# Moving a mixing layer's row work and products into the slots of the expert layer before it

## The diff under test

The third layer's rows and mixing become a list of small stages for each chunk, and each stage is put into a slot. `rows_at(n)` puts the rows of chunk c into ten slots from n = 19 + 13 c on (19, 32, 45, 58). `MIX_FROM` puts the mixing of chunk c into eight slots from n = 35, 43, 58 and 66 on. The slots now run to n = 73, and there is no loop behind them. Buffers no longer used by the attention take the gate rows and the mixed values; the decays get a buffer of their own, PSUM banks 4 to 7 hold the products. The values are loaded from memory for each chunk straight into place, in pieces of 32 numbers. GpSimd makes every hidden tile (with ScalarE's extra +1 copy), and for chunks 0 to 2 it also scales and adds the mixed values; VectorE does so for chunk 3. The constants for the fourth layer move to slot 57.

```diff
-        LAST_SLOT = FIRST + STEPS + 4
+        MIX_FROM = (35, 43, 58, 66)
+        CONSTANTS_AT = STEPS + 3
+        LAST_SLOT = FIRST + MIX_FROM[CHUNKS - 1] + 8
-        DVE_HIDDEN = FIRST + 11
...
+        def rows_at(n):
+            c, i = divmod(n - (HT + 4 + DOWN_LAG), HT)
+            return (c, i) if 0 <= c < CHUNKS and i < 10 else (None, None)
+        def mixed_at(n):
+            for c in reversed(range(CHUNKS)):
+                if n >= MIX_FROM[c]:
+                    return c, n - MIX_FROM[c]
+            return None, None
...
     def fused_pool(pool):
             def step(s, n):
-                if 1 <= n <= DVE_HIDDEN:
+                if 1 <= n <= EXPERT_TILES:
                     hidden(n - 1)
...
+                if n == CONSTANTS_AT:
+                    slot_constants(pool)
+                c, m = mixed_at(n)
+                if m == 6:
+                    mix_root(c)
+                    if c < CHUNKS - 1:
+                        mix_add(c)
...
     def fused_dve(dve):
+            def running_rows(c):
+                R = chunk_rows(c)
+                dve.wait_ge(row_act, 2 * (c + 1))
...
+            def combine(c):
+                dve.wait_ge(dmat_taken, c + 1)
+                dve.wait_ge(qk_ps, 2 * c + 2)
...
+            def mix(n):
+                c, i = rows_at(n)
+                if i == 4:
+                    forget_rows(c)
+                if i == 6:
+                    running_rows(c)
+                if i == 9:
+                    copy_floor(c)
+                c, m = mixed_at(n)
+                if m == 2:
+                    combine(c)
+                if m == 4:
+                    divide_and_centre(c)
+                if m == 6:
+                    mix_variance(c)
+                if m == 7 and c == CHUNKS - 1:
+                    mix_add(c)
             def step(s, n):
                 finish(s, n)
                 attend(*divmod(s, SLOTS))
-                if DVE_HIDDEN + 2 <= n:
-                    if n - 2 < EXPERT_TILES:
-                        hidden(n - 2)
                 if 1 <= n <= EXPERT_TILES:
                     dve.wait_ge(z_ready, n)
                     weigh(n - 1)
                 if 0 <= n < EXPERT_TILES:
                     gated(n)
                 attend_late(*divmod(s, SLOTS))
+                mix(n)
...
     def fused_act(act):
-                if n >= DVE_HIDDEN:
-                    return
                 act.wait_ge(tanh_done, n + 1)
                 act.activation(hact[:, n % 2, :], hact[:, n % 2, :], ACT.Copy, bias=1.0).then_inc(act_ready, 1)
...
+            def mix(n):
+                c, i = rows_at(n)
+                if i == 1:
+                    copy_gates(c)
+                if i == 5:
+                    forget_rows(c)
+                if i == 7:
+                    floor_rows(c)
+                c, m = mixed_at(n)
+                if m == 1:
+                    decays(c)
+                if m == 5:
+                    squares(c)
...
     def spread_sp(sp):
+            def load_rows(c):
+                sp.wait_ge(gates_ready, c + 1)
+                for row, dst in ((0, ig_r), (GATE_ROW, fg_r)):
+                    sp.dma_start(dst[chunk_rows(c), :],
+                                 gates[row:row + NH, :].rearrange("h (b s) -> h b s", s=S)).then_inc(rows_in, 16)
+            def place_rows(c):
+                sp.wait_ge(g_ready, c + 1)
...
+            for n in range(MIX_FROM[CHUNKS - 1]):
                 if n < EXPERT_TILES:
...
+                c, i = rows_at(n)
+                if i == 3:
+                    load_rows(c)
+                if i == 7 and c > 0:
+                    place_rows(c)
+                if i == 8 and c == 0:
+                    place_rows(c)
...
     def fused_pe(pe):
+            def mix(n):
+                c, i = rows_at(n)
+                if i == 0:
+                    gate_products(c)
+                if i == 8:
+                    turn_floor(c)
+                c, m = mixed_at(n)
+                if m == 0:
+                    log_d(c)
+                if m == 1:
+                    q_dot_k(c)
+                if m == 3:
+                    mix_outputs(c)
```

More of the change, by code:

```diff
@@ L106, in build @@
         zeros = moe_region("zeros", [P, ZEROS])
-        ctx_tok = mlstm_region("ctx_tok", [P, TILES, D])
+        by_query = moe_region("by_query", [NH + 2, NH, TPC, S])
+        decay = moe_region("decay", [P, TPC, NH, S])
         loaded = {}
@@ L321, in build @@
         gk_summed = sem("gk_summed")
-        gates = mlstm_region("gates", [GR, TILES * P])
+        gates = kT
         gates_ps, gates_ready = sem("gates_ps"), sem("gates_ready")
@@ L387, in ln_copy, with chunk_rows, mix_root, mix_add @@
             act.activation(xnT_all[:, chunk_cols(c)], ps[:, SHARED, :], ACT.Copy).then_inc(L.xnT_ready, 1)
+        def chunk_rows(c):
+            return slice(c * SPC * NH, (c + 1) * SPC * NH)
         def fused_pool(pool):
+            def mix_root(c):
+                pool.wait_ge(hvar_ready, c + 1)
+                pool.tensor_tensor(hv[:, :], hv[:, :], minus_half[:, :], ALU.pow).then_inc(hrstd_ready, 1)
+            def mix_add(c):
+                pool.wait_ge(hrstd_ready, c + 1)
+                pool.tensor_tensor(hn, hn, hv[:, :].unsqueeze(2).to_broadcast([P, TPC * NH, DH]),
+                                   ALU.mult).then_inc(mix_step, 1)
+                pool.wait_ge(mix_step, 2 * c + 1)
+                pool.tensor_tensor(hd, hd, w["out_scale"][:, :].unsqueeze(1).to_broadcast([P, TPC, D]),
+                                   ALU.mult).then_inc(mix_step, 1)
+                pool.wait_ge(mix_step, 2 * c + 2)
+                xc = x[:, chunk_tiles(c), :]
+                pool.tensor_tensor(xc, xc, hd, ALU.add).then_inc(C.x_updated, 1)
             def add_bo(c):
@@ L552, in gated @@
                                          ALU.add, ALU.mult).then_inc(z_ready, 1)
[L554 to L562, removed]
             def add_experts(c):
@@ L569, in add_experts, with forget_rows @@
                 dve.wait_ge(Bf.x_updated, c + 2)
+            def forget_rows(c):
+                R = chunk_rows(c)
+                dve.wait_ge(rows_in, 16 * 2 * (c + 1))
+                dve.scalar_tensor_tensor(t0[R, :], fg_r[R, :], -1.0, fg_r[R, :], ALU.mult,
+                                         ALU.min).then_inc(minus_abs_ready, 1)
+                st.step(dve.tensor_scalar(t1[R, :], fg_r[R, :], 0.0, None, ALU.min))
+            def running_rows(c):
+                R = chunk_rows(c)
+                dve.wait_ge(row_act, 2 * (c + 1))
+                st.step(dve.tensor_tensor(t1[R, :], t1[R, :], t0[R, :], ALU.subtract))
+                st.step(dve.tensor_tensor_scan(cum[R, :], ones_r[R, :], t1[R, :], 0.0, ALU.mult, ALU.add))
+                dve.tensor_tensor(g_r[R, :], ig_r[R, :], cum[R, :], ALU.subtract).then_inc(g_ready, 1)
+                dve.wait_ge(g_ready, c + 1)
+                st.step(dve.tensor_tensor_scan(m_r[R, :], g_r[R, :], g_r[R, :], -3e38, ALU.max, ALU.max))
+                dve.tensor_scalar(neg_m[R, :], m_r[R, :], -1.0, None, ALU.mult).then_inc(neg_m_ready, 1)
+                dve.tensor_tensor(t2[R, :], cum[R, :], m_r[R, :], ALU.add).then_inc(row_max_ready, 1)
@@ new lines, in copy_floor @@
+            def copy_floor(c):
+                dve.wait_ge(en_turned, c + 1)
+                src = ps[0:S, SHARED, 0:SPC * NH].rearrange("s (h p b) -> s p h b", h=NH, b=2)
+                for b2 in range(2):
+                    last = dve.tensor_copy(en_tok[S * b2:S * b2 + S, chunk_tiles(c), :], src[:, :, :, b2])
+                last.then_inc(en_copied, 1)
+            def combine(c):
+                dve.wait_ge(dmat_taken, c + 1)
+                dve.wait_ge(qk_ps, 2 * c + 2)
+                for h in range(NH):
+                    at = (h // 2) * TPC * S
+                    qk = ps[:, QK + h % 2, at:at + TPC * S].rearrange("p (j s) -> p j s", s=S)
+                    last = dve.scalar_tensor_tensor(decay[:, :, h, :], qk, float(1 / np.sqrt(np.float32(DH))),
+                                                    decay[:, :, h, :], ALU.mult, ALU.mult)
+                last.then_inc(cmat_ready, 1)
@@ new lines, in divide_and_centre @@
+            def divide_and_centre(c):
+                W = DH + 1
+                dve.wait_ge(h_ps, c + 1)
+                o = ps[:, LOGD:LOGD + 2, 0:2 * NH * W].rearrange("p a (n d) -> p a n d", d=W)
+                na = n_a[:, :, :].rearrange("p (a j) h -> p a (j h)", a=2)
+                st.step(dve.tensor_copy(na, o[:, :, :, DH]))
+                st.step(dve.scalar_tensor_tensor(n_b[:, :, :], n_a[:, :, :], -1.0, n_a[:, :, :], ALU.mult, ALU.max))
+                if c == 0:
+                    dve.wait_ge(en_copied, 1)
+                st.step(dve.tensor_tensor(n_a[:, :, :], n_b[:, :, :], en_tok[:, chunk_tiles(c), :], ALU.max))
+                st.step(dve.tensor_scalar(n_b[:, :, :], n_a[:, :, :], MLSTM_EPS, None, ALU.add))
```

(194 more changed lines are left out.)

142 lines of the change are left out of this document (8 added, 134 removed).

## What the kernel has to compute

```python
ig = concat(q, k, v) @ igate_kernel + igate_bias      # 4 heads
fg = concat(q, k, v) @ fgate_kernel + fgate_bias
cs = cumsum(log_sigmoid(fg), axis=2)
log_D = where(causal, cs - cs.T, -inf) + ig.T
max_log_D = max(log_D, axis=-1)
D = exp(log_D - max_log_D)
C = (q @ k.T / sqrt(32)) * D
norm = maximum(abs(sum(C, -1)), exp(-max_log_D))
h = (C / (norm + 1e-6)) @ v
x = x + (h - mean(h)) * rsqrt(var(h) + 1e-5) * outnorm_scale   # per head
```

## Where the time went without the edit

| what | before |
|---|---|
| median time of 3 runs | 523.41 us |
| profiled execution: time, span | 520.15 us, 517.4 us |
| busy share of span: PE / DVE / ACT / POOL | 67% / 53% / 35% / 39% |
| granted TensorE clock (share of full), 0 to 200 us | 1.00 |
| granted TensorE clock, 200 to 300 us | 0.90 |
| granted TensorE clock, 300 to 380 us | 0.50 |
| z on VectorE (L551), x52 | 747 ns each |
| weighing on VectorE (L542), x44 | 786 ns each |
| hidden tile on GpSimd (L417), x32 | 1319 ns each |
| hidden tile on VectorE (L561), 100 to 276 us, x20 | 701 ns each |
| up eviction (L691), tanh (L680) on ScalarE, x52 each | 688, 625 ns each |
| a head norm's root on GpSimd (L1156), at 345.27 us | 2.91 us |

### Profiler output for the unedited kernel

The page is one execution under the profiler, slowest core; times in us unless marked ns, Lnnn a source line. Parts: engine busy times, 40 slices in busy tenths (PEclk is TensorE's granted clock), DMA queues, the critical chain, the costliest instruction groups (busy, mean ns, idle before and its releaser), DMA issues.

```text
span 517.4 us, 7329 instructions
## 1 busy us (share of the span) xinstructions
PE 344.4 (67%) x2618; PEld 232.9 (45%) x2618; DVE 275.6 (53%) x746; ACT 180.0 (35%) x317; POOL 199.4 (39%) x208
## 2 busy tenths in 40 slices
PE   5899998989879998898984587650812273444300
PEld 4566656555556555554631254350702163434200
DVE  8465866587486866787861124658586020101204
ACT  1456555665656655443532322200100030000000
POOL 4953323333213424201007002334000777888770
PEclk9999999999999999999998555555556585666755
DMA  6860021112111122368512000000201223333337
GB/s 193 321 219 2 1 84 43 47 56 46 39 64 40 41 65 47 84 236 235 170 29 86 6 1 1 0 2 0 81 1 22 62 50 47 46 49 46 30 35 243
DMA packets 28448, 37.13 MB, mean 72 GB/s; under 512 B 7798, under 2 KB 17366, under 8 KB 28156
## 3 DMA queue, kind: packets, MB, share of 16 engines
q1 hardware_dynamic: 20544, 29.77, 19.0%
q0 software_dynamic: 6144, 4.72, 6.3%
q10 hardware_dynamic: 1728, 2.23, 1.3%
HBM read 29.74 MB, written 6.84 MB: 71 GB/s over the span
## 4 chain that ended last, share of the span: by engine, by line
PE 21%; POOL 14%; DVE 12%; issue 6%; DMA 5%; ACT 2%; SPq 0%; ACTq 0%; DVEq 0%; POOLq 0%
POOL sums L1397 8%; POOL slots L1387 5%; PE ps L1199 4%; PE ps L941 3%; PE ps L1224 2%; PE ps L913 1%; PE ps L914 1%; PE ps L1050 1%; PE ps L915 1%; DMA sums_in<-sums 1%; PE ps L1202 1%; PE ps L1587 1%; DMA slots<-slot_rows,slot_row 1%; DVE hT L561 1%; DMA slot_rows<-gsel 1%
## 5 line engine op out<-in xcount | busy, mean ns | idle before, releaser
L417 POOL TENSOR_TENSOR hT<-hact,hbuf 128x512 f32<-128x512 f32 x32 | 42.2, 1319 | 102.1 <-ACT hact L684 90.4
L691 ACT ACTIVATE up_a<-ps,b_sb 128x512 f32<-128x512 f32 x52 | 35.8, 688 | 85.5 <-PE ps L915 85.5
L941 PE MATMUL ps<-hT,wexp_sb 128*128 128x512 f32 x104 | 55.3, 613 | 8.8 <-DVE hT L561 5.4
L913 PE MATMUL ps<-xh,wh 128*128 128x512 f32 x104 | 50.9, 489 | 2.3 <-DVE zbuf L551 2.3
L551 DVE SCALAR_TENSOR_TENSOR zbuf<-ps,b_sb,up_a 128x512 f32<-128x512 f32 x52 | 38.8, 747 | 25.3 <-ACT up_a L691 25.1
L1387 POOL DMA_INDIRECT slots<-slot_rows,slot_row x32 | 31.0, 968 | 43.3 <-issue 43.3
L1499 DVE TENSOR_TENSOR zbuf<-hact,ps 96x512 f32<-96x512 f32 x8 | 5.5, 684 | 71.8 <-PE ps L1587 71.8
L914 PE MATMUL ps<-xl,wh 128*128 128x512 f32 x104 | 41.2, 396 | 0.0
L915 PE MATMUL ps<-xh,wl 128*128 128x512 f32 x104 | 41.0, 394 | 0.0
L1578 PE MATMUL ps<-ident_sb,slots 128*128 128x128 f32 x32 | 8.0, 398 | 46.8 <-DMA slots<-slot_rows,slot_row 46.8
L367 POOL TENSOR_TENSOR ln_rstd<-ln_var,minus_half 128x4 f32<-128x4 f32 x12 | 13.1, 1094 | 56.8 <-DVE ln_var L362 56.7
(11 more groups left out here) (206 smaller groups left out, 763.8 us busy)
## 6 DMA issues: line engine op xcount, KB each, us to landing
wexp_sb<-in_wexp SPq DMA_DIRECT2D x8, 640.0 KB, 7.1
spread<-rw_rows SPq DMA_DIRECT2D x16, 256.0 KB, 3.4
wexp_sb<-in_wexp SPq DMA_DIRECT2D x1, 2496.0 KB, 10.4
sums<-zeros SPq DMA_DIRECT2D x2, 1088.0 KB, 6.4
spread<-rw_rows SPq DMA_DIRECT2D x8, 224.0 KB, 3.1
wl_raw<-in_wexp SPq DMA_DIRECT2D x1, 1664.0 KB, 7.4
spread<-rw_rows SPq DMA_DIRECT2D x8, 192.0 KB, 4.2
spread<-rw_rows SPq DMA_DIRECT2D x8, 160.0 KB, 3.5
```

Of the source, the lines that this page charges most:

```text
L417: pool.tensor_tensor(hT[:, n % 2, :], hact[:, n % 2, :], hbuf[:, n % 2, :], ALU.mult).then_inc(h_ready, 1)
L691: act.activation(up_a[:, n % 2, :], ps[:, UP, :], ACT.Identity, bias=w["b1"][:, k:k + 1]).then_inc(up_ready, 1)
L913: pe.matmul(o, high, xh[:, cols], start=True, stop=False, skip_group_check=True)
L941: pe.matmul(ps[:, DOWN, :], w["wexp0"][:, k, 2 * P:3 * P], hT[:, n % 2, :], start=first, stop=final, skip_group_check=True).then_inc(h_use ...
```

## Timing with the edit

Change in run time: +2.2%.

The changed kernel took 533.88 us (median of 4 runs, 533.35 to 534.33) against 523.23 us before: ratio 1.022, 95% interval 1.0165 to 1.0275. It is slower by 10.7 us. The profiled execution spans 531.5 us (517.4 before, in an execution of 520.15 us that was faster than the median, so the traces lie 14.1 us apart and the medians 10.7).

A forecast was written before the change was run, and what follows sets the result against it. It took TensorE to bound the late expert slots and a chain of small steps the stretch behind; 523.4 - 37 (stretch) + 31 (slots: 21 products, about 10 stalls) = 517 us. Forecast 516 us, 502 to 533 in 8 of 10.

The forecast's parts named there:

- Where it acts: Late slots of the first expert layer: bound by TensorE, 2.25 us a slot; behind the layer: a 95 us chain of small steps.
- Added products: In the slots: three gate rows (1.7 us each) and two mixings (8 us each) add 21 us of TensorE at high clock.
- The stretch behind: Last yT to fourth layer's first turning: three rounds go (45.7 us), some 8 us come back, so about 37 us shorter.
- Stalls in the slots: VectorE's dividing and centring, GpSimd's root and wide operations each stall some 3 us a chunk; less overlap, about 10 us.
- The strongest way to slower: In the slots: VectorE, ScalarE, GpSimd bursts don't overlap, row transfers queue behind expert loads; 45 us, total 531 (slower overall: 0.32).

## Review

### Why the prediction was wrong

**Where it acts: right.** TensorE bounds the late slots (2.25 us a slot before the change), and the stretch behind the layer is a chain of small steps.

**Added products: right.** I had 21 us of products moved into the slots (8 us for each of two mixings, 1.7 us for each of three gate rows); they took 23.7 us there, 21.7 of it from slot 32 on. They are paid nearly in full: with three quarters of the mixing's products of chunks 0 and 1 left out, 12.0 us of them, the slots got 9.9 us shorter and the kernel took 521.7 us instead of 533.9.

**The stretch behind: the mechanism right, the size nearly.** It was to shrink by 37 us and shrank by 33.8 (95.1 to 61.3 us). I took off three rounds of 15.25 us and gave 8 back, of which 7 were to be chunk 2's mixing, which delays chunk 3's rows because VectorE takes it first. 11.9 came back. The delay is there: chunk 3's running sums began 5.6 us after their logarithm was done, behind chunk 2's dividing (346.05 against 340.42 us), and from the last yT to chunk 3's first decay product 34.1 us went by, where before the rows of all four chunks had taken 22.7.

**Stalls in the slots, "less what overlaps, about 10 us": this step failed.** All that the slots paid beside the products was 23.9 us: 47.6 us (the layer's last yT was copied at 315.8 us instead of 268.2) less 23.7 us. It consists of 12.7 us more of idle TensorE from slot 32 on, 9.4 us by which the same old products ran longer, and 1.8 us before slot 32. The second was not in my sum at all: it had the products at the high clock, while in those slots the granted clock was 0.88, and before 1.00. TensorE had been without a product for 6.0 of 60.0 us there and now was for 18.7 of 103.9 us.

**The main cause of the measured outcome:** the work went to the one place where TensorE had next to nothing to spare (busy for 54.05 of 60.04 us), and beside the added products came stalls, and old products that ran longer in slots of a lower clock, which together cost as much again. The slots paid 47.6 us for a stretch that got 33.8 us shorter: 13.8 us in the traces, 10.7 us in the medians. The products alone are enough to make the difference: without 12.0 us of them the kernel is level with the one before (ratio 1.0001, 0.9971 to 1.0031). Mixing a chunk in the slots is even so a gain by itself: with chunk 1 mixed behind the layer instead, the slots were 9.1 us shorter, the stretch behind 18.5 us longer and the kernel 7.2 us slower (541.1 us). What probably brings little is moving the rows of three chunks; no run moved them back, so this is argued. Their price before was mostly latency, paid once for four chunks (22.7 us from the last yT to the first decay product), and the last chunk still pays it (34.1 us). What they cost the slots is not settled: with their products, table loads and row operations cut the kernel took 526.7 us, 7.2 us less, but only 3.1 us of that lay in the slots from slot 32 on.

**The strongest way to slower** put 45 us on the slots and 531 us on the kernel; that is about what came (47.6 and 533.9 us). Of its two mechanisms the bursts are shown only in part: with GpSimd's root and wide operations cut for two chunks the kernel was 3.1 us faster (530.8 us) and the slots 3.9 us shorter. That row transfers queue behind expert loads is not what the trace shows: from slot 32 to the last yT no engine's wait ends with a transfer, and TensorE's only wait for the rows' transfers, 1.4 us, lies behind the layer.

**Open.** The runs that took away single causes of waits made the slots 3.9 us (GpSimd's burst) and 4.1 us (two table loads around the logarithm, in each of three chunks) shorter, in one trace each, with times not clear of noise (530.8 and 530.9 us); the hidden tile back on VectorE gave nothing (534.7 us). They don't add up to 23.9 us. The trace of the changed kernel shows what stood before TensorE's longest stalls, 14.2 of the 18.7 us: the table loads of chunk 1's rows beside VectorE's combining of chunk 0 (2.85 us, to 244.70), GpSimd's burst of chunk 0 (3.63, to 267.32), VectorE's dividing of chunk 1 (2.12 and 0.97, to 298.58), the table loads of chunk 2's rows together with GpSimd's burst of chunk 1 (2.83, to 309.10), and VectorE's running sums of chunk 2 (1.82, to 314.32). No run took out VectorE's share. What lowered the clock is open too: from 225 to 230 us it was granted at 0.62 while TensorE was busy without a gap, most of it with decay products; with three quarters of these left out the same stretch ran at 1.00, but the clock fell later, to 0.50 from 250 to 255 us, and over all these slots it was 0.87 against 0.88.

### What to carry to other kernels

Before filling the slots of a stage, look at the engine that ends them: work for that same engine is moved, not hidden, and its gain is only the difference between its price in the two places. Ask also whether what is moved is work or latency; the latency of a stage that handles all parts at once is not divided by moving three of four parts away, since the last part keeps it. And a wait that names an engine is tried by giving the work to another engine: here TensorE waited for the hidden tile on VectorE at least as long as it had on GpSimd, and the time stayed (534.7 and 533.9 us).

### What the runs showed of the hardware

Small VectorE operations with two inputs waited here for the whole of GpSimd's operation. In the run with the row work cut to one column (timeline: start, duration, engine, line, operation):

```profile
303.86 1.26 POOL L424 TENSOR_TENSOR x_sb<-x_sb,qT 128x512 f32<-128x512 f32 x1
304.01 1.12 DVE L616 TENSOR_TENSOR g_r<-ig_r,cum 32x1 f32<-32x1 f32 x1
305.08 2.48 POOL L453 TENSOR_TENSOR hT<-hact,hbuf 128x512 f32<-128x512 f32 x2
...
305.17 1.18 DVE L618 TENSOR_TENSOR_SCAN m_r<-g_r 32x1 f32<-32x1 f32 x1
306.38 0.14 DVE L619 TENSOR_SCALAR neg_m<-m_r 32x1 f32<-32x1 f32 x1
...
306.45 1.12 DVE L620 TENSOR_TENSOR row_t<-cum,m_r 32x1 f32<-32x1 f32 x1
```

The subtraction of 32x1 numbers took 1.12 us and ended at 305.13, with GpSimd's addition (305.12); the scan (1.18 us) and the next addition (1.12 us) ended with GpSimd's two hidden tiles; the one-input operation between them took 0.14 us. Not every one-input operation is spared: in the changed kernel an addition of a constant to 128x16 numbers took 1.22 us, to the end of GpSimd's hidden tile, and 174 ns elsewhere.

```profile
291.35 1.28 POOL L447 TENSOR_TENSOR hT<-hact,hbuf 128x512 f32<-128x512 f32 x1 [2.60 <-ACT hact L801]
291.45 1.22 DVE L643 TENSOR_SCALAR n_b<-n_a 128x16 f32<-128x16 f32 x1
```

Before the change GpSimd did little in these slots (5.50 us busy of 60.04, 43.71 of 103.87 after), so giving it the hidden tiles also slows some of VectorE's small operations. The Trainium skill, SBUF — State Buffer, section Who interferes with whom, says that a VectorE instruction with two SBUF inputs contends with a GpSimd instruction that reads SBUF. The lines of the two-input operations agree (1.12 to 1.18 us).

A switch to the logarithm and back cost ScalarE two loads of 1.28 us each, in front of the logarithm and of the next tanh. The Trainium skill, ScalarE: Activation LUTs, section What ACT_TABLE_LOAD costs, has about 1283 ns for one; the trace agrees.
